# A graph-attention and expert kernel on eight cores: mask 0 requested from ScalarE's queue, parameter work moved out of the attention stage

## The chip, the cores and the metric

The kernel runs on all 8 cores of one Trainium2 chip, one program, each core with its own rows of the graph. The time is that of the slowest core, in microseconds on the device. The engines of a core are TensorE (PE in the profile; PEld is its loading of weights), VectorE (DVE), ScalarE (ACT), GpSimd (POOL) and SyncE (SP, which here only issues transfers); 16 DMA engines move the data.

## The reference

Two residual layers on `x` of shape (8, 1024, 128), with `adj` (8, 1024, 1024) of zeros and ones:

```python
xn = layernorm(x)
h = einsum('bnd,od->bno', xn, W)
e = (h @ a_left)[:, :, None] + (h @ a_right)[:, None, :]
e = where(e > 0, e, 0.2 * e)
e = where(adj == 0, -1e9, e)
x = x + einsum('bij,bjd->bid', softmax(e), h)

xn = layernorm(x)
w = softmax(mean(xn, axis=0) @ Wr + br)               # per node, 8 experts
h = relu(bn1(xn @ W1 + b1))                           # for each expert
h = relu(bn2(h @ W2 + b2))
x = x + sum_over_experts(w * (h @ Wo + bo))
```

`bn1` and `bn2` are batch normalisations with fixed parameters: a scale and a shift for each expert and column, which the kernel works out from `v1, v2, g1, g2, b1, b2, m1, m2, be1, be2`.

## The kernel before

Each core owns 128 of the 1024 nodes for all 8 batches. The order of the instructions on each engine is written out by hand, and semaphores tie the engines together; no planner takes part.

**Transfers.** SyncE issues all of them, on one queue, in a written order: `front` (all small parameters and the first half of batch 0 of `x`, 384 KB), the second half of batch 0 (256 KB), batch 1 (512 KB), the rows of `adj` for batches 0 and 1 (512 KB each), batch 2, mask 2, and so on, with the three weight arrays between them. `adj_t` has three slots, the `x` tiles six.

**Start.** VectorE takes the statistics of W (`W_stats`, `W_mean`) and centres it (`Wc`); TensorE turns it into the score weights, which ScalarE copies (`wr_b`, `Wc_views`). VectorE takes `batch_stats(0)` in two halves (the second waits for the second transfer), and then `node_sums(0)`, eight weighted sums. GpSimd meanwhile works on the normalisation parameters: `bn_t` (variance + eps), the power that gives `bn_s` for the second layer, its product with `g2` (`s2_ready`), then `rstd(0)` (a variance `n_var` and a power `n_rstd`), and the power for the first layer. VectorE does `node_scores(0)` (`r_kept`) and `own_score(0)` (`l_col`) for batch 0; from batch 1 on GpSimd does these. GpSimd's other parameter operations (product, difference, product, sum, negation, 16 columns for both layers) follow `scaled(0)`.

**Attention.** For step s, one per batch: TensorE spreads `r_kept` into two banks by transposes (`row_scores`) and adds the non-edges from `mask`, which ScalarE makes out of `adj` (`non_edges`); ScalarE takes the leaky part (`rising`, tile `slope_part`); VectorE forms `scores`; ScalarE the exponentials (`probs`); TensorE transposes them, ScalarE copies them (`probsT`), TensorE multiplies by the scaled nodes `xs` (`attend`, GpSimd's `scaled`) and projects; VectorE adds the residual (`x1`). Between these VectorE takes statistics and sums for batch s + 2. At s = 3 to 6 the second layer norm of pairs of batches begins (`rstd2` on GpSimd, `normalise`, `tokens`).

**Experts.** There are 16 units: unit k is expert k % 8 on half k // 8 of the tokens. `layer1` is done in three passes on values split into a rounded part and a remainder (`w1_hi`, `w1_lo`, `xT_hi`, `xT_lo`; `fp32r` in the profile). The rounding of W1 is ScalarE's `weights_hi`, in two parts at s = 6, the remainder GpSimd's `weights_lo`. `layer2` is done in one full-precision product (two instructions in the profile) for units outside the list `SPLIT2` and in three passes for units in it: before, units 7 to 14. For a split unit the activations are rounded by ScalarE's `round_a1` and VectorE takes the remainder (`remainder1`). `gate` (VectorE) multiplies by the routing weights, which are known once `logits`, `route_e`, `route` and their transposed copies `route_b` are done; `round_gated` and `remainder2` split the result for `layer3`. `relu1(0)` needs the parameters (`bn_step`), and `second_weights_lo(1)` waits for the route (`route_step`).

## Time and profile before

| | |
|---|---|
| time, median of 3 runs | 99.81 us (99.64 to 99.89) |
| the profiled execution | 99.68 us, span of its slowest core 97.9 us |
| spans of the 8 cores | 97.1 to 97.9 us |
| TensorE busy | 88.0 us, 90% of the span |
| VectorE busy | 75.6 us, 77% |
| ScalarE busy | 74.6 us, 76% |
| GpSimd busy | 53.2 us, 54% |
| moved by the DMA engines | 10.73 MB |

The span runs from the first to the last instruction of a core; the time of the execution is a little longer. A share of the whole span is a mean over stages that have different limits, so the prediction reads it by stretches of time. In a row of the timeline the columns are start, duration, engine, line, operation, what is written from what, and in brackets how long the engine had been idle and what released it. Times are from the span's start.

### The profile page before, as it was taken

How to read it: one execution, taken by the hardware profiler on the slowest of the kernel's cores; microseconds unless marked ns; L12 is line 12 of the kernel's file. 1: busy time of each engine (PE TensorE's matmuls, PEld its weight loads, DVE VectorE, ACT ScalarE, POOL GpSimd, SP SyncE). 2: the span in 40 equal slices, each digit the busy share in tenths (PEclk: the TensorE clock that was granted, in tenths of full speed). 3: DMA queues.
4: the chain of work that ended last, by engine and by line, in shares of the span. 5: the costliest groups of instructions: out<-in, count | busy, mean ns of one | idle time of the engine just before them, and what ended most of it. 6: DMA issues, size and time to landing. Idle time of an engine off the chain costs nothing.

```text
span 97.9 us, 1826 instructions; the slowest of 8 cores (97.1 to 97.9 us)
## 1 busy us (share of the span) xinstructions
PE 88.0 (90%) x521; PEld 71.4 (73%) x521; DVE 75.6 (77%) x285; ACT 74.6 (76%) x132; POOL 53.2 (54%) x71
## 2 busy tenths in 40 slices
PE   3699948898889999999969999999999999999980
PEld 3597847787687998999768867776486788567750
DVE  0437999999999999998378614318498999899970
ACT  5034779978797999899998977899969585979500
POOL 4449799999899888989988854850000000000000
PEclk9999999999999999999999999999999999999999
DMA  2789999999999991000000000000000000200003
GB/s 78 208 289 342 325 318 296 316 308 290 342 186 280 241 290 39 7 0 0 0 0 0 7 0 0 0 0 0 0 0 0 7 0 0 107 7 0 0 0 107
DMA packets 3322, 10.73 MB, mean 110 GB/s; under 512 B 368, under 2 KB 624, under 8 KB 3312
## 3 DMA queue, kind: packets, MB, share of 16 engines
q1 hardware_dynamic: 3312, 10.62, 35.9%
q8 instruction: 4, 0.07, 0.3%
q14 instruction: 6, 0.05, 0.1%
HBM read 10.09 MB, written 0.52 MB: 108 GB/s over the span
## 4 chain that ended last, share of the span: by engine, by line
PE 42%; DVE 34%; ACT 8%; DMA 5%; issue 5%; POOL 2%; SPq 0%; DVEq 0%
DVE y_out L645 11%; DVE n_stats L639 9%; DVE score L679 7%; PE bank L998 6%; DMA front_sb<-x_pairs 5%; PE bank L931 4%; PE bank L981 4%; PE bank L983 4%; PE bank L982 4%; PE bank L1020 2%; ACT slope_part L474 2%; PE bank L1006 2%; PE bank L1017 2%; PE bank L1018 2%; PE bank L1003 2%
## 5 line engine op out<-in xcount | busy, mean ns | idle before, releaser
L931 PE MATMUL bank<-probsT,xs 128*128 128x128 f32 x128 | 16.1, 279 | 1.9 <-ACT probsT L457 1.9
L931 PEld LDWEIGHTS bank<-probsT,xs 128*128 128x128 f32 x128 | 15.0, 192 | 2.8 <-issue 2.7
L645 DVE CUSTOM_DVE_ANT_0 y_out<-front_sb,wr_b 128x128 f32<-128x128 f32 x64 | 16.1, 307 | 0.0
L382 POOL TENSOR_TENSOR xs<-front_sb,n_rstd 128x1024 f32<-128x1024 f32 x8 | 15.2, 1905 | 0.0
L360 POOL TENSOR_TENSOR n_rstd<-n_var,minus_half 128x8 f32<-128x8 f32 x8 | 14.0, 1750 | 0.7
L514 ACT ACTIVATE a<-bank,bn_t,bn_s 128x512 f32<-128x512 f32 x16 | 12.4, 773 | 2.4 <-PE bank L983 2.4
L639 DVE BATCH_NORM_STATS2 n_stats<-front_sb 128x6 f32<-128x256 f32 x32 | 11.6, 409 | 1.6 <-DMA front_sb<-x_pairs 1.6
L891 PE MATMUL bank<-ident,r_kept 128*128 128x128 f32 x64 | 10.0, 284 | 2.4 <-DVE neg_max L679 1.8
L483 ACT ACTIVATE probs<-score,neg_max 128x1024 f32<-128x1024 f32 x8 | 9.3, 1157 | 2.5 <-DVE neg_max L679 2.5
L474 ACT ACTIVATE slope_part<-bank,l_col 128x512 f32<-128x512 f32 x16 | 10.1, 691 | 1.2 <-PE bank L895 1.2
L891 PEld LDWEIGHTS bank<-ident,r_kept 128*128 128x128 f32 x64 | 7.7, 143 | 4.0 <-POOL r_kept L368 2.0
L464 ACT ACTIVATE mask<-adj_t,big 128x1024 bf16<-128x1024 int32 x8 | 9.3, 1163 | 1.1 <-DMA adj_t<-adj 1.1
L761 DVE TENSOR_TENSOR a_lo<-a_g,a_hi 128x512 fp32r<-128x512 f32 x12 | 8.3, 690 | 2.0 <-ACT a_hi L457 1.6
L679 DVE CUSTOM_DVE_ANT_0 score<-bank,slope_part 128x1024 f32<-128x1024 f32 x8 | 9.7, 1213 | 0.1
L457 ACT ACTIVATE a_hi<-a_g 128x512 fp32r<-128x512 f32 x12 | 7.3, 625 | 2.6 <-DVE a_g L739 2.3
L457 ACT ACTIVATE probsT<-bank 128x512 f32<-128x512 f32 x16 | 8.8, 609 | 0.0
L918 PE MATMUL bank<-ident,probs 128*128 128x128 f32 x64 | 8.3, 273 | 0.0
L981 PE MATMUL bank<-xT_hi,w_hi 128*128 128x512 f32 x16 | 8.1, 507 | 0.0
L918 PEld LDWEIGHTS bank<-ident,probs 128*128 128x128 f32 x64 | 7.3, 141 | 0.1
L998 PE MATMUL bank<-a,w_raw 128*128 128x512 f32 x14 | 7.2, 599 | 0.0
L909 PE MATMUL bank<-ident 128*128 128x128 f32 x30 | 5.7, 358 | 1.6 <-POOL ident L345 1.6
L739 DVE SCALAR_TENSOR_TENSOR a_g<-bank,neg_t,route_b 128x512 f32<-128x512 f32 x9 | 6.7, 748 | 0.3 <-issue 0.3
(134 smaller groups left out, 194.8 us busy)
## 6 DMA issues: line engine op xcount, KB each, us to landing
adj_t<-adj SPq DMA_DIRECT2D x8, 512.0 KB, 7.7
front_sb<-x_pairs SPq DMA_DIRECT2D x7, 512.0 KB, 8.9
w_raw<-weights SPq DMA_DIRECT2D x3, 512.0 KB, 7.1
front_sb<-front SPq DMA_DIRECT2D x1, 384.0 KB, 2.9
front_sb<-x_pairs SPq DMA_DIRECT2D x1, 256.0 KB, 5.2
out_T<-y_out SPq DMA_DIRECT2D x1, 256.0 KB, 2.2
out_T<-y_out SPq DMA_DIRECT2D x2, 128.0 KB, 1.9
```

What stands on the lines that cost most here:

```text
L360: tt(n_rstd[:, b % 3], n_var[:, b % 2], minus_half[:, 0:T], ALU.pow).then_inc(n_rstd_ready, 1)
L382: tt(xs[:, b % XS_SLOTS].rearrange("p (t e) d -> p t e d", e=2), pair_view(x_t[:, b % X_SLOTS]), n_rstd[:, b % 3].rearrange("p (t e) -> p ...
L457: return nc.scalar.activation(dst, src, ACT.Copy)
L474: nc.scalar.activation(slope_part[:, b % 2, half(h)], rb[:, half(h)], ACT.Relu, bias=l_col[:, b % 2:b % 2 + 1], scale=1.0 / KEEP).then_inc ...
L514: nc.scalar.activation(a1[:, k % A1_SLOTS], bank[:, k % 2], ACT.Relu, bias=bn_t[:, e:e + 1], scale=bn_s[:, e:e + 1]).then_inc(a1_ready, 1)
L639: last = v.bn_stats(n_stats[:, b % 2, t], x_t[:, b % X_SLOTS, t * 2 * D:(t + 1) * 2 * D])
L645: return v.tensor_tensor_reduce(products, pair_view(x_t[:, b % X_SLOTS])[:, t // 2, t % 2], weights, 1.0, 0.0, ALU.mult, ALU.add, out)
L679: v.tensor_tensor_reduce(score[:, b % 2], rb, slope_part[:, b % 2], -(1.0 - SLOPE), 3e38, ALU.add, ALU.min, neg_max[:, b % 2:b % 2 + 1]).t ...
L891: mm(rb[:, t * P:(t + 1) * P], r_kept[:, b % 2, t:t + 1].to_broadcast([P, P]), ident[:], start=(t % 4 == 0), stop=False, is_transpose=True)
L918: last = nc.tensor.transpose(bank[:, 2 + h, t * P:(t + 1) * P], probs[:, b % 2, q * P:(q + 1) * P], ident[:])
L931: last = mm(attT_ps, xs[:, b % XS_SLOTS, t], probsT[:, b % 2, t * P:(t + 1) * P], start=(t == 0), stop=(t == T - 1))
L998: mm(bank[:, 2 + k % 2], w_raw[:, 1, e * P:(e + 1) * P], a1[:, k % A1_SLOTS], start=True, stop=True).then_inc(z2_ready, 1)
```

## The change

- Transfers: `adj` of batch 0 is no longer in SyncE's order; ScalarE issues it as its first instruction, on its own queue. `mask_ready` now counts two for batch 0, whose mask is made and used in halves.
- GpSimd: the power for the first layer stands ahead of `rstd(0)`; `node_scores` and `own_score` of batch 0 are GpSimd's; the parameter operations after `scaled(0)` are gone from there. Those of the first layer (eight columns) follow `weights_lo(0)`, those of the second layer are VectorE's new `second_shifts`, ahead of the second half of batch 0's statistics. `weights_lo(1)` follows the sums of the tokens, and `second_weights_lo(1)` waits for gate 3.
- The rounding of W1 is VectorE's at s = 6, in one instruction, in place of ScalarE's two.
- `SPLIT2` is units 4 to 14. The rounding of units 4 and 5 is VectorE's, ahead of the gates; that of unit 6 ScalarE's.
- TensorE transposes the route ahead of `layer2(4)`, and ScalarE copies it ahead of `relu2(4)`; `relu2(5)` comes directly after `relu1(6)`.

```diff
-        SPLIT2 = list(range(7, LAST))
+        SPLIT2 = list(range(4, LAST))
...
-                    sp.wait_ge(mask_ready, b - ADJ_SLOTS + 1)
+                    sp.wait_ge(mask_ready, b - ADJ_SLOTS + 2)
...
             load_x(1)
-            load_adj(0)
             load_adj(1)
...
             def weights_lo(part):
-                pool.wait_ge(w_hi_ready, part + 1)
+                pool.wait_ge(w_hi_ready, 1)
...
             tt(bn_s[:, E:], bn_s[:, E:], pair[1][:, E:], ALU.mult).then_inc(s2_ready, 1)
-            rstd(0)
-
             tt(bn_s[:, 0:E], bn_t[:, 0:E], minus_half[:, 0:E], ALU.pow).then_inc(bn_step, 1)
-            rstd(1)
-            node_scores(1)
-            own_score(1)
+            for b in range(2):
+                rstd(b)
+                node_scores(b)
+                own_score(b)
             scaled(0)
-            pool.wait_ge(bn_step, 3)
-            tt(bn_s[:, 0:E], bn_s[:, 0:E], pair[1][:, 0:E], ALU.mult).then_inc(bn_step, 1)
-            tt(bn_t[:], pair[2], pair[3], ALU.subtract).then_inc(bn_step, 1)
-            pool.wait_ge(bn_step, 5)
-            pool.wait_ge(s2_ready, 1)
-            tt(bn_t[:], bn_t[:], bn_s[:], ALU.mult).then_inc(bn_step, 1)
-            pool.wait_ge(bn_step, 6)
-            tt(bn_t[:], bn_t[:], pair[4], ALU.add).then_inc(bn_step, 1)
-            pool.wait_ge(bn_step, 7)
-            nc.gpsimd.tensor_scalar(neg_t2[:], bn_t[:, E:], -1.0, 1.0, ALU.mult, ALU.mult).then_inc(bn_step, 1)
...
             weights_lo(0)
+            pool.wait_ge(bn_step, 3)
+            tt(bn_s[:, 0:E], bn_s[:, 0:E], pair[1][:, 0:E], ALU.mult).then_inc(bn_step, 1)
+            tt(bn_t[:, 0:E], pair[2][:, 0:E], pair[3][:, 0:E], ALU.subtract).then_inc(bn_step, 1)
+            pool.wait_ge(bn_step, 5)
+            tt(bn_t[:, 0:E], bn_t[:, 0:E], bn_s[:, 0:E], ALU.mult).then_inc(bn_step, 1)
+            pool.wait_ge(bn_step, 6)
+            tt(bn_t[:, 0:E], bn_t[:, 0:E], pair[4][:, 0:E], ALU.add).then_inc(bn_step, 1)
             rstd2(2)
-            weights_lo(1)
...
+            weights_lo(1)
             second_weights_lo(0)
             rstd2(3)
...
-            pool.wait_ge(route_step, 2)
+            pool.wait_ge(gate_ready, 4)
             second_weights_lo(1)
...
+                for cols in ([half(0), half(1)] if b == 0 else [slice(0, N)]):
+                    nc.scalar.activation(mask[:, b % 2, cols], adj_t[:, b % ADJ_SLOTS, cols], ACT.Relu, bias=big[:, 0:1],
+                                         scale=-MASKED).then_inc(mask_ready, 1)
...
+            act.dma_start(adj_t[:, 0], adj[0]).then_inc(adj_loaded[0], 16)
             act.wait_ge(wr_psum, 1)
...
-                if s == B - 2:
-                    weights_hi(0)
...
-                    act.wait_ge(bn_step, 8)
+                    act.wait_ge(bn_step, 7)
+                    act.wait_ge(t2_step, 3)
...
-                if s == B - 2:
-                    weights_hi(1)
...
-            relu2(4)
             act.wait_ge(rtb_psum, 1)
             copy(route_b[:, 0:4].rearrange("p e f -> p (e f)"), bank[:, 4]).then_inc(rtb_ready, 1)
             act.wait_ge(rtb_psum, 2)
             copy(route_b[:, 4:8].rearrange("p e f -> p (e f)"), bank[:, 5]).then_inc(rtb_ready, 1)
+            relu2(4)
...
+            def second_shifts():
+
+                dve.wait_ge(bn_step, 2)
+                v.tensor_tensor(bn_t[:, E:], pair[2][:, E:], pair[3][:, E:], ALU.subtract).then_inc(t2_step, 1)
+                dve.wait_ge(t2_step, 1)
+                dve.wait_ge(s2_ready, 1)
+                v.tensor_tensor(bn_t[:, E:], bn_t[:, E:], bn_s[:, E:], ALU.mult).then_inc(t2_step, 1)
+                dve.wait_ge(t2_step, 2)
+                v.tensor_tensor(bn_t[:, E:], bn_t[:, E:], pair[4][:, E:], ALU.add).then_inc(t2_step, 1)
+                dve.wait_ge(t2_step, 3)
+                v.tensor_scalar(neg_t2[:], bn_t[:, E:], -1.0, None, ALU.mult).then_inc(t2_step, 1)
...
+            def weights_hi():
+                dve.wait_ge(w_loaded[0], 16)
+                v.tensor_copy(w1_hi[:], w_raw[:, 0]).then_inc(w_hi_ready, 1)
...
+            def round_a1(k):
+                j = SPLIT2.index(k)
+                dve.wait_ge(a1_ready, k + 1)
+                v.tensor_copy(a1_hi[:, j % 2], a1[:, k % A1_SLOTS]).then_inc(a1_hi_ready, 1)
...
             v.tensor_scalar(Wc[:], W_sb, W_mean[:, 0:1], None, ALU.subtract).then_inc(W_step, 1)
+            second_shifts()
             batch_stats(0, range(TP // 2, TP))
...
             node_sums(0, range(T))
-            node_scores(0)
             dve.wait_ge(Wc_ready, 1)
             own_sum(0)
-            own_score(0)
             batch_stats(1)
...
                     tokens_lo(s - 6)
+                if s == 6:
+                    weights_hi()
...
+            for k in (4, 5):
+                round_a1(k)
+                remainder1(k)
+            dve.wait_ge(t2_step, 4)
             for k in range(LAST):
                 gate(k)
+                if k == 3:
+                    remainder1(6)
...
-            layer2(4)
-
             pe.wait_ge(route_step, 2)
             pe.wait_ge(xlo_ready, B // 2)
             for e in range(E):
                 last = nc.tensor.transpose(bank[:, 4 + e // 4, (e % 4) * P:(e % 4 + 1) * P], route[:, e:e + 1].to_broadcast([P, P]), ident[:])
                 if e % 4 == 3:
                     last.then_inc(rtb_psum, 1)
+            layer2(4)
```

## Rows read from the trace of the kernel before

**Rows 1.** Windows, core 0: length, busy (count) of PE, PEld, DVE, ACT, POOL, clock, DMA share, GB/s.
```profile
9.50:40.00 30.50, 27.07 (x210) 24.01 (x211) 30.29 (x163) 26.86 (x45) 27.20 (x37) 1.00 0.89 264
50.00:94.00 44.00, 43.87 (x207) 32.30 (x207) 32.82 (x62) 34.91 (x63) 11.12 (x12) 1.00 0.02 7
63.50:70.80 7.30, 7.30 (x30) 4.36 (x29) 3.58 (x7) 7.07 (x12) 1.26 (x1) 1.00 0.00 0
```

**Rows 2.** Span and granted clock of a core.
```profile
core 3: 97.1 us, clock 1.000
```

**Rows 3.** Timeline of core 3, VectorE.
```profile
5.86 0.75 DVE L639 BATCH_NORM_STATS2 n_stats<-front_sb 128x6 f32<-128x256 f32 x2 [0.99 <-DMA front_sb<-x_pairs]
```

**Rows 4.** Timeline of core 1, GpSimd.
```profile
4.42 0.21 POOL L405 TENSOR_SCALAR bn_t<-front_sb 128x16 f32<-128x16 f32 x1 [2.49 <-DMA front_sb<-front]
```

**Rows 5.** Timeline of core 0, the start until the first scores.
```profile
1.63 0.42 SPq L300 DMA_DIRECT2D front_sb<-x_pairs  x1
...
3.68 0.21 POOL L405 TENSOR_SCALAR bn_t<-front_sb 128x16 f32<-128x16 f32 x1 [1.74 <-DMA front_sb<-front]
3.97 1.66 POOL L407 TENSOR_TENSOR bn_s<-bn_t,minus_half 128x8 f32<-128x8 f32 x1
...
6.42 0.75 DVE L639 BATCH_NORM_STATS2 n_stats<-front_sb 128x6 f32<-128x256 f32 x2 [1.59 <-DMA front_sb<-x_pairs]
...
7.26 0.20 POOL L350 TENSOR_SCALAR n_var<-n_stats 128x8 f32<-128x8 f32 x1 [1.35 <-DVE n_stats L639]
...
7.55 1.76 POOL L360 TENSOR_TENSOR n_rstd<-n_var,minus_half 128x8 f32<-128x8 f32 x1
...
9.35 0.17 DVE L672 TENSOR_TENSOR r_kept<-r_raw,n_rstd 128x8 f32<-128x8 f32 x1 [0.46 <-POOL n_rstd L360]
...
9.78 1.15 ACT L464 ACTIVATE mask<-adj_t,big 128x1024 bf16<-128x1024 int32 x1 [1.07 <-DMA adj_t<-adj]
9.89 1.40 DVE L639 BATCH_NORM_STATS2 n_stats<-front_sb 128x6 f32<-128x256 f32 x4
...
11.54 1.26 ACT L474 ACTIVATE slope_part<-bank,l_col 128x512 f32<-128x512 f32 x2 [0.62 <-PE bank L895]
...
13.13 1.21 DVE L679 CUSTOM_DVE_ANT_0 score<-bank,slope_part 128x1024 f32<-128x1024 f32 x1
```

**Rows 6.** Windows, core 0, first transfers: the last two columns are DMA share, GB/s.
```profile
1.50:3.50 2.00, 1.90 (x9) 1.91 (x10) 0.00 (x0) 0.50 (x1) 0.35 (x2) 1.00 0.72 205
3.50:6.50 3.00, 2.22 (x10) 1.84 (x10) 1.28 (x6) 0.42 (x2) 2.07 (x3) 1.00 0.83 254
```

**Rows 7.** DMA issues of the first 3 us: count, KB, us from issue to landing.
```profile
front_sb<-x_pairs SPq DMA_DIRECT2D x1, 512.0 KB, 6.6
front_sb<-front SPq DMA_DIRECT2D x1, 384.0 KB, 2.9
front_sb<-x_pairs SPq DMA_DIRECT2D x1, 256.0 KB, 5.2
```

**Rows 8.** Timeline of core 0, around the last attention steps.
```profile
47.34 0.65 ACT L457 ACTIVATE w_hi<-w_raw 128x512 fp32r<-128x512 f32 x1
...
48.05 0.35 DVE L689 SCALAR_TENSOR_TENSOR x<-bank,row_rcp,front_sb 128x128 f32<-128x128 f32 x1 [1.99 <-PE bank L939]
...
49.17 1.22 DVE L679 CUSTOM_DVE_ANT_0 score<-bank,slope_part 128x1024 f32<-128x1024 f32 x1
...
49.77 2.02 PE L931 MATMUL bank<-probsT,xs 128*128 128x128 f32 x16 [0.74 <-ACT probsT L457]
...
55.33 0.68 DVE L745 CAST wo_hi<-w_raw 128x1024 fp32r<-128x1024 f32 x1
```

**Rows 9.** Chain that ended last, core 0: start, us, what.
```profile
70.04 0.86 PE bank L998 x2
...
76.36 0.23 PE bank L1003
```

**Rows 10.** Timeline of core 0, VectorE after the first four gates.
```profile
70.35 0.69 DVE L761 TENSOR_TENSOR a_lo<-a_g,a_hi 128x512 fp32r<-128x512 f32 x1 [1.29 <-ACT a_hi L457]
```

More of the change, by code:

```diff
@@ L65, in gat_moe @@
         prm = small[:, D + 2 + 2 * E:D + 2 + 12 * E]
+        pair = [prm[:, 2 * E * i:2 * E * (i + 1)] for i in range(5)]
         bo_T = small[:, D + 2 + 12 * E:D + 2 + 13 * E]
@@ L165, in gat_moe @@
         bn_step = sem("bn_step")
+        t2_step = sem("t2_step")
         w_hi_ready = sem("w_hi_ready")
@@ L401, in _ @@
             nc.gpsimd.tensor_scalar(neg_ident[:], ident[:], -1.0, 1.0, ALU.mult, ALU.mult).then_inc(neg_ident_ready, 1)
-            pair = [prm[:, 2 * E * i:2 * E * (i + 1)] for i in range(5)]
             pool.wait_ge(front_loaded, 16)
@@ L463, in non_edges @@
                     act.wait_ge(rb_psum, 2 * b - 2)
-                nc.scalar.activation(mask[:, b % 2], adj_t[:, b % ADJ_SLOTS], ACT.Relu, bias=big[:, 0:1],
-                                     scale=-MASKED).then_inc(mask_ready, 1)
+                for cols in ([half(0), half(1)] if b == 0 else [slice(0, N)]):
+                    nc.scalar.activation(mask[:, b % 2, cols], adj_t[:, b % ADJ_SLOTS, cols], ACT.Relu, bias=big[:, 0:1],
+                                         scale=-MASKED).then_inc(mask_ready, 1)
             def rising(b):
@@ L521, in relu2 @@
                 nc.scalar.activation(a2[:, k], bank[:, 2 + k % 2], ACT.Relu, bias=bn_t[:, E + e:E + e + 1]).then_inc(a2_ready, 1)
-            def weights_hi(part):
-                act.wait_ge(w_loaded[0], 16)
-                copy(w1_hi[:, half(part)], w_raw[:, 0, half(part)]).then_inc(w_hi_ready, 1)
             def second_weights_hi():
@@ L611, in _ @@
                 relu1(tick)
+                if tick == 6:
+                    relu2(5)
                 if tick in SPLIT2:
@@ L616, in _ @@
                         round_gated(k)
-                if tick == 6:
-                    relu2(5)
                 if tick == 8:
@@ L661, in own_sum @@
                 dot(b, 0, wl_b, xw_one[:], l_raw[:, b:b + 1]).then_inc(lw_ready, 1)
-            def own_score(b):
-                dve.wait_ge(lw_ready, b + 1)
-                dve.wait_ge(n_rstd_ready, b + 1)
-                v.tensor_scalar(l_col[:, b % 2:b % 2 + 1], l_raw[:, b:b + 1], n_rstd[:, b % 3, 0:1], None, ALU.mult).then_inc(l_ready, 1)
-            def node_scores(b):
-                dve.wait_ge(n_rstd_ready, b + 1)
-                dve.wait_ge(r_raw_ready, b + 1)
-                v.tensor_tensor(r_kept[:, b % 2], r_raw[:, b % 2], n_rstd[:, b % 3], ALU.mult).then_inc(r_ready, 1)
+            def second_shifts():
[8 more added lines that the diff above has]
+                v.tensor_scalar(neg_t2[:], bn_t[:, E:], -1.0, None, ALU.mult).then_inc(t2_step, 1)
             def scores(b):
@@ L900, in row_scores @@
                     pe.wait_ge(neg_ident_ready, 1)
-                pe.wait_ge(mask_ready, b + 1)
+                pe.wait_ge(mask_ready, b + 2 if b >= 1 else 1)
                 non_edges(0)
@@ L904, in row_scores @@
                     rows(1)
+                else:
+                    pe.wait_ge(mask_ready, 2)
                 non_edges(1)
@@ L1054, in output_shifts @@
                 pe.wait_ge(w_loaded[2], 16)
-                pe.wait_ge(bn_step, 8)
+                pe.wait_ge(t2_step, 3)
                 pe.wait_ge(attT_ready, 3 + part)
```

## The prediction

> **What bounds the kernel now.** I read the stretches first [rows 1]: from 9.5 to 40 us VectorE is busy for 30.29 of 30.50 us, so the attention stage is VectorE's queue and nothing else; from 50 to 94 us TensorE is, for 43.87 of 44.00. What starts late in one of these queues ends late. In between lie two hand-overs: the start (until the first `scores`), where VectorE waits for data, and 40 to 50 us, where ScalarE is the bound.
>
> Then I compared the cores. Core 3's span is 97.1 us [rows 2], that of core 0, the slowest, 97.9. Its statistics of the second half of batch 0 start at 5.86 us [rows 3], those of core 0 at 6.42 us [rows 5]: 0.56 us at the start come out as 0.8 us at the end. So a delay of the first tiles is not absorbed later. I call the start of these statistics S (6.42) and the landing of `front` L (3.63 on core 0, 4.37 on core 1, each 0.05 us ahead of GpSimd's first parameter operation, at 3.68 and 4.42) [rows 4, 5].
>
> **The start, without the moved transfer.** Before, on core 0 [rows 5]: `n_var` starts at S + 0.84 = 7.26, `n_rstd` at 7.55 for 1.76, VectorE stands until `r_kept` at 9.35, ScalarE's `slope_part` runs 11.54 to 12.80, and `scores(0)` starts at 13.13, because VectorE itself is busy until then.
>
> Two things change. The power of the first-layer scales (1.66 us, the row at 3.97) now stands ahead of `rstd(0)`. GpSimd is free at L + 0.05 + 0.29 + 1.74 (operation and hand-over, 3.97 to 5.71) + 0.20 + 1.70, about L + 4.0. So `n_var` starts at V = the later of L + 4.0 and S + 0.84. From V: 0.29, `n_rstd` 1.76, `r_kept` now on GpSimd 0.05 after it, then 3.45 from the start of `r_kept` to the end of `slope_part` (9.35 to 12.80), less about 0.1 since the transposes no longer meet a mask that is ready only at 10.93, plus 0.1 to `scores(0)`: V + 5.55. The half masks, each about half of 1.15 us, end long before the transposes; in two pieces they cost ScalarE some 0.1 us more, in idle time.
>
> VectorE no longer waits for `n_rstd`: it goes from its sums straight to batch 1. From S it needs 2.47 for the rest of the statistics and the eight sums (to 8.89, where its 0.46 of idle begins), 0.24 for `own_sum`, and 3.24 for batch 1 (9.89 to 13.13): S + 5.95. GpSimd's chain, at least S + 6.39, therefore decides. Before it was S + 6.71. The gain is 0.3 us where S rules. On core 0, with L + 4.0 = 7.65, it gives 13.2: no gain. On core 1, with L = 4.37, V is 8.37 and `scores(0)` 13.9: some 0.8 us late.
>
> The four small operations of `second_shifts` (about 0.2 us each, like `r_kept`) stand ahead of the second half of batch 0's statistics. They wait for the scale at L + 2.3, and end at about L + 2.9 = 6.55: 0.1 us behind S, or nothing if S moves. Taken off GpSimd at 15.7 to 17.5 us, they and the first-layer half free 1.8 us of an engine that VectorE doesn't wait for there: zero.
>
> **The moved transfer.** This is the large term. Before, what is asked for first arrives first: `front` (384 KB) in 2.9 us, the half of batch 0 (256 KB) in 5.2, batch 1 (512 KB) in 6.6, each from its issue [rows 7]. The engines are busy at 0.72 in 1.5 to 3.5 us and 0.83 in 3.5 to 6.5 us, at 205 and 254 GB/s [rows 6]. That is 0.41 + 0.76 = 1.17 MB by 6.5 us, about `front`, the half batch and batch 1 together. Mask 0, 0.52 MB, is now asked for beside `front`. Whatever the order between two queues, it stands ahead of the half batch, where nothing but `front` stood. The half batch then has the same bytes ahead of it, itself included, as batch 1 had, and that landed at 1.63 + 6.6 = 8.2 us [rows 5, 7]. By the rate, 0.52 MB at 254 GB/s is 2.1 us, which would be 8.4. Against that, the engines have some idle share to give. I take S = 7.9, +1.5. Bounds: 0 (the idle share takes it all) and +2.1; the value stands near the upper end because batch 1's landing is a row and the idle share only a possibility.
>
> With S = 7.9 GpSimd's chain gives 7.9 + 6.39 = 14.3 against 13.13: **+1.2 us**. If `front` itself is interleaved with the mask, 0.90 MB must land: 0.41 by 3.5 us and 0.49 at 254 GB/s, L = 5.4, V = 9.4, `scores(0)` at 14.95: +1.8. That is the upper bound. The early mask gives back only the 0.1 us counted above.
>
> By the Trainium skill, *DMA: Bandwidth & Descriptors*, section *Queues, rings and completion order*, the queues of SyncE and ScalarE are rings on the same 16 engines, served in turn a packet at a time; section *Rules for kernel authors* says that spreading transfers over SyncE and ScalarE doesn't help bandwidth. By that rule the second queue brings none, as the sum has it; if it did bring its own, the start term would be near zero. The busy shares of 0.72 and 0.83 agree with the rule; no row of before has a second data queue.
>
> **Between 40 and 75 us.** ScalarE loses the two castings of W1 (0.65 us busy, 0.52 until the next) [rows 8]. The first frees `slope_part(7)` by 0.5 us, but `scores(7)` at 49.17 stands behind the residual at 48.05 and its statistics on VectorE, and does not move. Without both, the copies of the transposed probabilities and so TensorE's attention product of batch 6 start 0.45 us earlier. VectorE takes the cast in one piece at about 46.1 (0.68 as for Wo [rows 8]), in its idle time ahead of 48.05: zero; without that cover it would cost 0.7. GpSimd's four first-layer parameter operations, about 0.3 us each with their waits (0.20 busy for the same width at 7.26 [rows 5]), come behind `weights_lo(0)` and end near 51.0; `relu1(0)` waits for them, at 52.1. They push `rstd2(2)` and VectorE's `normalise(2)` by some 0.4 us; TensorE has `layer1(1)` to do before it wants those tokens. So TensorE runs 0.45 ahead from its product at 49.77 on [rows 8].
>
> Units 4 to 6 of layer 2 in three passes of 0.23 instead of two that take 0.86 together [rows 9] save 0.16 each: 0.5 us of TensorE. But ScalarE is busy for 7.07 of 7.30 us between 63.5 and 70.8 [rows 1], and gets one more rounding (0.55 us), that of unit 6; this eats the 0.45. The rounded activations of gate 2 then come at the same 70.3 us as before, and VectorE's stall of 1.29 ends there [rows 10]. VectorE's own new work (rounding and remainders of units 4 and 5, about 2 us; the remainder of unit 6, 0.6) lies in its 2.3 us of waiting for the route and in this stall: zero. Later ScalarE is free earlier for gate 4 and VectorE's remainder of gate 4 no longer waits for it, so I put TensorE about **0.3 us** ahead at unit 8, and the rest follows. Bounds: a gain of 0.95 (0.45 + 0.5, nothing eaten) and a loss of 0.3 (GpSimd's longer queue of 1.2 us makes `rstd2(3)` late).
>
> **Sum.** The profiled execution took 99.68 us for a span of 97.9 (1.8 lie around it); the median of the three is 0.13 more. +1.2 - 0.3 = +0.9, and 0.1 for the cores on which `front` lands late: **100.8 us**.
>
> **Rivals.**
> - *The mask's transfer is nearly hidden.* For: a share of 0.28 idle in 1.5 to 3.5 us. Against: the bytes ahead of the half batch still double. Then the power ahead of `rstd(0)` decides on the cores like core 1: +0.8 - 0.3, of which the slowest core shows about +0.4: 100.2. Chance 0.16.
> - *Faster.* The place is the end of the attention stage and ScalarE's queue at 63.5 to 70.8 us: if those give the 0.95 and the start costs no more than 0.3, it is 99.2. It decides once the half batch lands before 7.0 us on all cores. For: VectorE's waits at 48 and 58 us are real. Against: the 7.07 of 7.30 us on ScalarE. Chance 0.14.
> - *`front` is interleaved with the mask.* +1.8 - 0.3, and on cores with L already at 4.37 up to 0.7 more on the start: 101.5. Chance 0.14.
> - *The forecast*, S between 7.4 and 8.4: 0.56, its own range 100.3 to 101.2.
>
> Less than 0.3% (0.3 us) can't be told from no change here. Slower: the forecast, the interleaved case and half of the hidden one, 0.78. Same: the other half, 0.08. Faster: 0.14. The range leaves out most of the faster case and the end of the interleaved one: 99.5 to 101.7.
>
> **What would show it.** In the changed kernel's profile: the half batch lands at 7.5 to 8.4 us; `n_var` starts then + 0.84, or at L + 4.0; `scores(0)` at about 14.3; VectorE has no gap from there to the last batch's statistics; the cast of W1 on VectorE lies ahead of a residual that still waits; TensorE's attention product of batch 6 starts 0.45 us earlier against `scores(0)` than before; the stall of VectorE ahead of gate 2's remainder is shorter by the new remainder. Wrong it would be made by a half batch that lands before 7 us, or by ScalarE being idle after 64 us.

## The result, and the profile after

The changed kernel takes **101.33 us** (median of four runs: 100.52, 100.96, 101.70 and 108.9; a disturbance made the last one long, the ratio leaves it out, and without it the median is 100.96) against 99.75 us for the kernel before: ratio **1.0134** [1.0097, 1.0171]. The profiled execution is the one of 101.70 us, at the upper end of the range that was forecast; its span is 99.9 us. So the kernel is slower by 1.3%, as forecast (100.8, range 99.5 to 101.7). The two terms of the sum, however, were both too small, a third that stood at zero was a gain, and these errors partly cancel.

Spans of the cores after (they were 97.1 to 97.9 before, [rows 2]):

```profile
core: us from the first to the last instruction, mean granted TensorE clock
core 0: 99.0 us, clock 0.999
...
core 6: 97.3 us, clock 1.000
core 7: 99.9 us, clock 0.999
```

The cores now lie 2.6 us apart, where they lay 0.8 us apart. The timeline of core 0 at the start, which answers to [rows 5]; columns are start, duration, engine, line, operation, and in brackets the idle time and what ended it:

```profile
0.72 0.40 ACTq L542 DMA_DIRECT2D adj_t<-adj  x1
0.73 0.38 SPq L313 DMA_DIRECT2D front_sb<-front  x1
...
6.69 0.29 DVE L791 BATCH_NORM_STATS2 W_stats<-front_sb 128x6 f32<-128x128 f32 x1 [6.69 <-DMA front_sb<-front]
6.74 0.21 POOL L405 TENSOR_SCALAR bn_t<-front_sb 128x16 f32<-128x16 f32 x1 [4.80 <-DMA front_sb<-front]
...
7.94 0.79 PE L1075 MATMUL bank<-Wc,front_sb 128*128 128x128 f32 x2 [3.84 <-DVE Wc L797]
...
9.48 0.17 DVE L664 TENSOR_SCALAR neg_t<-bn_t 128x8 f32<-128x8 f32 x1
9.56 0.75 DVE L630 BATCH_NORM_STATS2 n_stats<-front_sb 128x6 f32<-128x256 f32 x2
10.65 0.34 POOL L351 TENSOR_SCALAR n_var<-n_stats 128x8 f32<-128x8 f32 x1
11.07 1.78 POOL L361 TENSOR_TENSOR n_rstd<-n_var,minus_half 128x8 f32<-128x8 f32 x1
...
12.93 0.20 POOL L369 TENSOR_TENSOR r_kept<-r_raw,n_rstd 128x8 f32<-128x8 f32 x1
...
15.68 1.27 ACT L471 ACTIVATE slope_part<-bank,l_col 128x512 f32<-128x512 f32 x2 [2.69 <-PE bank L903]
...
16.98 1.23 DVE L671 CUSTOM_DVE_ANT_0 score<-bank,slope_part 128x1024 f32<-128x1024 f32 x1 [1.52 <-ACT slope_part L471]
```

The first row that uses `front` stands at 6.69 us in place of 3.63: `front` is 3 us late. On the eight cores it lands at 6.1 to 7.8 us (3.6 to 4.4 before), on core 7, the slowest, at 7.64. Everything down to `scores(0)` hangs on it. The DMA issues of the page of core 7 (KB of one, us from issue to landing), against [rows 7]:

```profile
adj_t<-adj ACTq DMA_DIRECT2D x1, 512.0 KB, 7.1
front_sb<-front SPq DMA_DIRECT2D x1, 384.0 KB, 6.9
front_sb<-x_pairs SPq DMA_DIRECT2D x1, 256.0 KB, 7.3
```

And the same windows as [rows 6] (duration, busy us of PE, PEld, DVE, ACT and POOL, then clock, DMA share, GB/s), for core 0:

```profile
1.50:3.50 2.00, 1.90 (x9) 1.90 (x10) 0.00 (x0) 0.94 (x1) 0.35 (x2) 1.00 0.82 246
3.50:6.50 3.00, 0.60 (x3) 0.30 (x2) 0.00 (x0) 0.00 (x0) 0.00 (x0) 1.00 1.01 290
```

The second queue did fill the idle share: 0.82 and 1.01 in place of 0.72 and 0.83, 246 and 290 GB/s in place of 205 and 254. It bought bytes and sold the landing of what was needed first: from 3.5 to 6.5 us VectorE, ScalarE and GpSimd do nothing (0.00 each; VectorE had 1.28 there before).

**Where the time goes on core 0.** `scores(0)` starts 3.85 us later (16.98 against 13.13). `scores(7)` is only 2.14 us later (51.31 against 49.17), and the last output tile 1.23 (95.89 against 94.66). So 1.71 us come back between the first and the last scores, and 0.91 behind them. (Core 0 is not the slowest any more. On core 7, which is, `scores(0)` starts 4.90 us later, 17.92 against 13.02, and the span grows by 2.3, from 97.6 to 99.9.) Of the 1.71, 1.55 come in one place: from `scores(1)` to `scores(2)` it was 6.25 us, now it is 4.70. In the kernel before, this stood there:

```profile
19.84 1.90 POOL L382 TENSOR_TENSOR xs<-front_sb,n_rstd 128x1024 f32<-128x1024 f32 x1
...
20.05 1.83 DVE L645 CUSTOM_DVE_ANT_0 y_out<-front_sb,wr_b 128x128 f32<-128x128 f32 x1
...
21.82 0.28 DVE L645 CUSTOM_DVE_ANT_0 y_out<-front_sb,wr_b 128x128 f32<-128x128 f32 x1
```

One of VectorE's weighted sums (two inputs in SBUF) took 1.83 us where its 63 sisters take about 0.28. It began while GpSimd's `xs` ran, and ended at 21.88, 0.14 us after it. VectorE was counted as busy all the while, so neither its share nor its waits show a stall; only the mean of the group does (307 ns before, 283 after). These are the sums of batch 3 behind `scores(1)`, and `xs` is GpSimd's `scaled(1)`, called `xs(1)` from here on. After, the same instructions read:

```profile
19.61 0.20 POOL L351 TENSOR_SCALAR n_var<-n_stats 128x8 f32<-128x8 f32 x1 [1.67 <-DVE n_stats L630]
...
22.04 1.92 POOL L383 TENSOR_TENSOR xs<-front_sb,n_rstd 128x1024 f32<-128x1024 f32 x1
...
23.89 0.27 DVE L636 CUSTOM_DVE_ANT_0 y_out<-front_sb,wr_b 128x128 f32<-128x128 f32 x1
...
24.09 0.30 DVE L636 CUSTOM_DVE_ANT_0 y_out<-front_sb,wr_b 128x128 f32<-128x128 f32 x1
```

Without the parameter operations GpSimd is ahead: it even waits 1.67 us for VectorE's statistics of batch 2. So `xs(1)` begins 0.67 us after `scores(1)` (at 21.37) in place of 2.31, and ends at 23.96, just as VectorE comes to the sums.

### The profile page after: what moved, and what is told of

The parts are those of the page before. It is cut to its first block, busy times and chain, and to the rows that moved or that the text cites. A ratio compares the mean times of both kernels' runs of the same rounds, so it can differ in the third digit from the quotient of the medians.

```text
span 99.9 us, 1846 instructions; the slowest of 8 cores (97.3 to 99.9 us)
## 1 busy us (share of the span) xinstructions
PE 88.0 (88%) x524; PEld 73.1 (73%) x524; DVE 77.3 (77%) x293; ACT 74.2 (74%) x132; POOL 53.8 (54%) x72
## 4 chain that ended last, share of the span: by engine, by line
PE 34%; DVE 30%; ACT 10%; issue 9%; DMA 7%; POOL 6%; DVEq 0%; ACTq 0%
DVE y_out L636 8%; DVE score L671 7%; DMA front_sb<-front 7%; DVE n_stats L630 7%; PE bank L941 4%; ACT slope_part L471 4%; PE bank L1008 4%; PE bank L991 3%; PE bank L993 3%; PE bank L992 3%; DVE a_g L731 2%; PE bank L899 2%; PE bank L1030 2%; PE bank L1013 2%; PE bank L1016 2%
## 5 line engine op out<-in xcount | busy, mean ns | idle before, releaser
L383 POOL TENSOR_TENSOR xs<-front_sb,n_rstd 128x1024 f32<-128x1024 f32 x8 | 15.7, 1965 | 0.2 <-issue 0.2
L636 DVE CUSTOM_DVE_ANT_0 y_out<-front_sb,wr_b 128x128 f32<-128x128 f32 x64 | 14.5, 283 | 0.0
L899 PE MATMUL bank<-ident,r_kept 128*128 128x128 f32 x64 | 10.4, 293 | 1.1 <-POOL r_kept L369 0.8
L461 ACT ACTIVATE mask<-adj_t,big 128x1024 bf16<-128x1024 int32 (+1 forms) x9 | 9.4, 1059 | 0.0
L754 DVE TENSOR_TENSOR a_lo<-a,a_hi 128x512 fp32r<-128x512 f32 x11 | 7.6, 690 | 0.2 <-ACT a_hi L453 0.2
L919 PE MATMUL bank<-ident 128*128 128x128 f32 x30 | 6.2, 381 | 1.6 <-POOL ident L346 1.6
L919 PEld LDWEIGHTS bank<-ident 128*128 128x128 f32 x30 | 6.0, 293 | 2.0 <-POOL ident L346 1.6
```

The source lines that it names most:

```text
L383: tt(xs[:, b % XS_SLOTS].rearrange("p (t e) d -> p t e d", e=2), pair_view(x_t[:, b % X_SLOTS]), n_rstd[:, b % 3].rearrange("p (t e) -> p ...
L636: return v.tensor_tensor_reduce(products, pair_view(x_t[:, b % X_SLOTS])[:, t // 2, t % 2], weights, 1.0, 0.0, ALU.mult, ALU.add, out)
L899: mm(rb[:, t * P:(t + 1) * P], r_kept[:, b % 2, t:t + 1].to_broadcast([P, P]), ident[:], start=(t % 4 == 0), stop=False, is_transpose=True)
L919: mm(bank[:, 5, 0:P], ident[:], ident[:], start=True, stop=True)
```

## The experiments

Ratios are to the kernel before, run on the same chip, with the 95% interval. "Landing" is that of `front`, on the eight cores of the profiled execution.

**1. Everything of the change but the queue** (in the changed kernel):

```
-            act.dma_start(adj_t[:, 0], adj[0]).then_inc(adj_loaded[0], 16)
...
             load_x(1)
+            load_adj(0)
             load_adj(1)
```

> The changed kernel with mask 0 back in SyncE's order behind batch 1; everything else of the change stays, the half masks too. Theory A (the late arrival of the parameters costs about 3 to 4 us at the start, and the rest of the change is worth some 2.5 us: one 1.55 us stall of VectorE behind GpSimd, and 0.9 us behind the attention stage): front lands at 3.6 to 4.4 us, the first scores at 13.2 to 13.9, and the time is 97.1 to 97.9 us. Rival B (the gains after the start exist only because everything started late, so that other engines caught up): the time is 99.3 to 99.9 us, as my prediction's -0.3 had it.

Measured: **98.25 us**, 0.983 [0.9779, 0.9882]. `front` lands at 3.8 to 4.7 us, `scores(0)` starts at 13.36 to 14.20. The time lies just above the range of theory A and well below that of its rival. The parameter and order part alone gains 1.7%, which the queue more than takes back.

**2. The queue alone** (in the kernel before).

```
             load_x(1)
-            load_adj(0)
             load_adj(1)
...
+            act.dma_start(adj_t[:, 0], adj[0]).then_inc(adj_loaded[0], 16)
             act.wait_ge(wr_psum, 1)
```

> The kernel before with one edit: mask 0 is requested by ScalarE at once. Theory A: front lands at 6 to 7.9 us in place of 3.6 to 4.4, the first scores start 2 us or more later, nothing gives that back, and the time is 102 us or more (101.7 to 104). My prediction's size (+1.2 at the start): 101.0. Rival B (slack later in the kernel absorbs a late start): 100 to 101.

Measured: **102.6 us**, 1.0281 [1.0255, 1.0307]. `front` lands at 6.3 to 7.7 us. The long interval from `scores(1)` to `scores(2)` is still there (19.44 to 25.70, 6.26 us). The product with experiment 1, 0.983 x 1.0281 = 1.0106, lies in the interval of the whole change: the parts add up.

**3. The same queue, used once `front` is in** (changed kernel):

```
+            act.wait_ge(front_loaded, 16)
             act.dma_start(adj_t[:, 0], adj[0]).then_inc(adj_loaded[0], 16)
```

> The changed kernel, in which ScalarE waits for the front transfer before it requests mask 0, still on its own queue. Theory A (what costs is that the mask shares the engines with front): front lands at 3.6 to 4.4 us as before; the half of batch 0 is held up by up to 1.5 us, so the time is 0.3 to 1.3 us over the version with mask 0 on SyncE's queue, 97.5 to 99. If a second queue as such is the trouble (setting it up, or its first transfer), it stays near 101.

Measured: **101.76 us**, 1.0209 [1.0176, 1.0242]: a miss. `front` was in time again, but the mask was not. Timeline of core 7:

```profile
4.51 0.38 ACTq L543 DMA_DIRECT2D adj_t<-adj  x1
4.57 0.21 POOL L405 TENSOR_SCALAR bn_t<-front_sb 128x16 f32<-128x16 f32 x1 [2.63 <-DMA front_sb<-front]
...
14.21 1.33 ACT L461 ACTIVATE mask<-adj_t,big 128x512 bf16<-128x512 int32 x2 [4.61 <-DMA adj_t<-adj]
```

The mask took 9.6 us from its issue (8.5 to 10.4 on the eight cores). Asked for at 3.7 to 4.5 us, its first packet moves only 3.6 to 4.2 us later, where it was 1.6 to 2.0 in the changed kernel; from then on, at about 8 us, its packets and those that SyncE had asked for take turns. Why the first one is so late is open. A queue of its own gave the mask no way past SyncE's transfers, and `scores(0)` went to 15.5 to 17.2 us. One thing came on top: while TensorE stood for the mask (2.1 us on core 0), the granted clock fell to 0.50 on five of the eight cores, and rose again at 16 to 20 us. Core 0, same columns as before:

```profile
14.00:16.00 2.00, 1.98 (x7) 1.46 (x8) 0.00 (x0) 1.78 (x4) 1.57 (x1) 0.50 0.39 98
```

So the 101.76 us are not the price of the late mask alone.

**4. The parameter block alone, moved one batch on** (kernel before; GpSimd's parameter operations behind `scaled(1)` in place of `scaled(0)`):

```
             scaled(0)
-            pool.wait_ge(bn_step, 3)
-            tt(bn_s[:, 0:E], bn_s[:, 0:E], pair[1][:, 0:E], ALU.mult).then_inc(bn_step, 1)
...
             for b in range(2, B + 1):
...
                 scaled(b - 1)
+                if b == 2:
+                    pool.wait_ge(bn_step, 3)
+                    tt(bn_s[:, 0:E], bn_s[:, 0:E], pair[1][:, 0:E], ALU.mult).then_inc(bn_step, 1)
...
```

> The kernel before with one edit: GpSimd's parameter operations (1.8 us) stand behind scaled(1) in place of behind scaled(0). GpSimd's work is the same, VectorE is not touched. Theory A (VectorE's weighted sum at 20.05 us took 1.83 us in place of 0.28 because GpSimd's scaled(1) had started 0.2 us ahead of it and held what both read through): scaled(1) starts 1.8 us earlier, the long sum is gone, and the time is 98.0 to 98.8 us. Rival (the long sum has another reason, a late transfer or the profile): 99.5 to 99.9 us, and the long sum is still there.

Measured: **99.92 us**, 1.0015 [0.9993, 1.0038], no change. The stall moved with the block, to `xs(2)`, on all eight cores:

```profile
23.91 1.91 POOL L382 TENSOR_TENSOR xs<-front_sb,n_rstd 128x1024 f32<-128x1024 f32 x1
...
24.40 1.56 DVE L646 CUSTOM_DVE_ANT_0 y_out<-front_sb,wr_b 128x128 f32<-128x128 f32 x1
```

Again the sum ends 0.14 us after `xs` (25.96 against 25.82). The mechanism holds; what I took for a gain was only a shift.

**5. The block back in its old place** (experiment 1 with all parameter operations behind `scaled(0)` again, and no `second_shifts`; the waits go back to `bn_step`):

```
             scaled(0)
+            pool.wait_ge(bn_step, 3)
+            tt(bn_s[:, 0:E], bn_s[:, 0:E], pair[1][:, 0:E], ALU.mult).then_inc(bn_step, 1)
...
             weights_lo(0)
-            pool.wait_ge(bn_step, 3)
...
-            second_shifts()
             batch_stats(0, range(TP // 2, TP))
```

> The version with mask 0 on SyncE's queue (98.25 us), with the whole parameter block back on GpSimd behind scaled(0), as before the change (VectorE's second_shifts and the block behind weights_lo(0) are gone). Theory A (a weighted sum that VectorE begins after GpSimd began scaled(b) stands until that is done): scaled(1) starts about 1.2 us later, at 19.7 us in place of 18.5 on core 0, a weighted sum of 1.2 to 1.6 us is back, and the time rises by 1.0 to 1.5 us to 99.2 to 99.8. Rival (the long sum of before had to do with ScalarE, TensorE or transfers at that moment, or with the start): no sum over 0.4 us, and 98.0 to 98.5 us.

Measured: **98.28 us**, 0.9855 [0.9839, 0.9872], as experiment 1: the rival's time, but theory A's long sum is back. Two cores of this one run tell why. Core 0 still meets `xs(1)`:

```profile
18.91 1.91 POOL L384 TENSOR_TENSOR xs<-front_sb,n_rstd 128x1024 f32<-128x1024 f32 x1
...
19.69 1.27 DVE L638 CUSTOM_DVE_ANT_0 y_out<-front_sb,wr_b 128x128 f32<-128x128 f32 x1
```

but its `scores(0)` was early (12.78). Core 5, whose `scores(0)` came 1.75 us later (14.53), does not:

```profile
19.60 1.91 POOL L384 TENSOR_TENSOR xs<-front_sb,n_rstd 128x1024 f32<-128x1024 f32 x1
...
21.44 0.27 DVE L638 CUSTOM_DVE_ANT_0 y_out<-front_sb,wr_b 128x128 f32<-128x128 f32 x1
```

With the block back, a sum stands for 1.05 to 1.27 us on five of the eight cores (0, 1, 2, 6, 7), and the middle core's `scores(7)` starts at 48.5 us in place of 47.8 in experiment 1. So the block's place does cost these cores some 0.75 us. The time doesn't show it, because the slowest core is another: core 5, whose TensorE spread `r_kept` slowly (1.97 us, see below), so that its VectorE came late enough to find `xs(1)` nearly over. In both experiments the slowest core is one of this kind, with no stall. What counts is GpSimd's lead on VectorE, and the block's place is one of the things that set it.

**6. No further split units** (experiment 1 with `SPLIT2` from 7 on, and without the roundings and remainders that VectorE took for 4 to 6).

```
-        SPLIT2 = list(range(4, LAST))
+        SPLIT2 = list(range(7, LAST))
...
-            for k in (4, 5):
-                round_a1(k)
-                remainder1(k)
```

> The version with mask 0 on SyncE's queue (98.25 us), with only units 7 to 14 of the second layer split, as before. Theory A (the three split units give TensorE 0.5 us and that reaches the end): 98.6 to 98.8 us. Rival, the step of my prediction (ScalarE's one rounding more eats what they give): 98.1 to 98.4 us.

Measured: **98.69 us**, 0.99 [0.9884, 0.9915]. From `scores(7)` to the last output core 0 takes 44.85 us, against 44.61 in experiment 1 and 45.49 before: the three units in three passes are worth 0.24 there (0.26 to 0.31 on the other cores).

**7. W1's rounding back on ScalarE** (experiment 1 with `weights_hi` as before).

```
+                if s == B - 2:
+                    weights_hi(0)
                 if s + 1 < B:
                     rising(s + 1)
...
-                if s == 6:
-                    weights_hi()
```

> The version with mask 0 on SyncE's queue (98.25 us), with W1's rounding back on ScalarE in two parts. Theory A (it makes TensorE's attention product of batch 6 start 0.4 us earlier against scores(7), and that reaches the end): 98.5 to 98.8 us, the product again 0.6 us behind scores(7). Rival (eaten by ScalarE's queue at the start of the expert stage): 98.1 to 98.4 us.

Measured: **98.91 us**, 0.9924 [0.9909, 0.994]; 44.93 us behind `scores(7)`, so this is worth 0.32 there, and 0.12 ahead of it (`scores(6)` to `scores(7)` 4.88 us against 4.76). TensorE's attention product of batch 6 starts 0.60 us behind `scores(7)` (49.60 against 49.00), in experiment 1 only 0.22 (47.95 against 47.73).

**8. The power behind batch 0's products** (experiment 1):

```
-            tt(bn_s[:, 0:E], bn_t[:, 0:E], minus_half[:, 0:E], ALU.pow).then_inc(bn_step, 1)
             for b in range(2):
                 rstd(b)
                 node_scores(b)
                 own_score(b)
+                if b == 0:
+                    tt(bn_s[:, 0:E], bn_t[:, 0:E], minus_half[:, 0:E], ALU.pow).then_inc(bn_step, 1)
```

> The version with mask 0 on SyncE's queue (98.25 us), with the power of the first-layer scales behind the products of batch 0 in place of ahead of rstd(0). Theory A (n_var starts at the later of L + 4.0 and S + 0.84, and the first decides on most cores): n_var starts at 6.9 to 7.4 us in place of 7.8 to 8.7, the first scores up to 0.8 us earlier (less where mask 0 lands late), and the time is 97.4 to 98.0 us. Rival (mask 0 or VectorE's sums decide): 98.1 to 98.4 us.

Measured: **97.89 us**, 0.9816 [0.9799, 0.9833], the fastest median here, though its interval lies inside that of experiment 1. `n_var` starts 3.66 us after `bn_t` in place of 3.91, and now waits for VectorE's statistics, which `second_shifts` holds back. Core 0:

```profile
7.36 0.17 DVE L665 TENSOR_SCALAR neg_t<-bn_t 128x8 f32<-128x8 f32 x1
7.44 0.75 DVE L631 BATCH_NORM_STATS2 n_stats<-front_sb 128x6 f32<-128x256 f32 x2
8.28 0.20 POOL L352 TENSOR_SCALAR n_var<-n_stats 128x8 f32<-128x8 f32 x1 [1.43 <-DVE n_stats L631]
```

So there were two chains of nearly one length behind `front`; taking one away gives 0.25 us, and then the other holds. And GpSimd loses its lead. The power now stands between its products of batch 0 and its work for batch 1, so on six of the eight cores `xs(0)` begins 1.0 to 1.4 us behind `scores(0)` in place of 0.2 or less. There a sum of batch 2 stands behind `xs(0)`: it takes 0.58 to 1.01 us, and `scores(1)` comes 4.7 to 5.1 us after `scores(0)` in place of 4.4.

**9. Mask 0 ahead of batch 1** (experiment 8, two lines of SyncE's order exchanged), since mask 0 is late on several cores in experiment 8.

```
+            load_adj(0)
             load_x(1)
-            load_adj(0)
             load_adj(1)
```

> The version with mask 0 on SyncE's queue and the power later (97.89 us), with mask 0 requested ahead of batch 1 in SyncE's order. Where mask 0 landed at 9.7 to 10.9 us and held ScalarE's half masks, it lands near 8.2 us. Theory A (mask 0 was the last to come for the first scores on most cores): first scores 0.3 to 0.7 us earlier, 97.2 to 97.6 us. Rival (batch 1, now about 1.5 us later, holds VectorE's sums ahead of the first scores in its place): 97.9 to 98.6 us.

Measured: **98.11 us**, 0.9852 [0.9803, 0.9902]: no gain. Where mask 0 was late, batch 1 is now. Core 7:

```profile
10.60 1.41 DVE L631 BATCH_NORM_STATS2 n_stats<-front_sb 128x6 f32<-128x256 f32 x4 [1.27 <-DMA front_sb<-x_pairs]
```

**10. The changed kernel with the power later** (the edit of experiment 8 in the changed kernel).

> The changed kernel as it is (101.33 us), with the power of the first-layer scales behind the products of batch 0. Theory A (n_var waits for L + 4.0, since front is so late that VectorE's statistics are done before; without the power only L + 2.3 and the statistics at about L + 3.7 count): n_var some 0.3 us earlier against front, 100.8 to 101.2 us. Rival (the power costs its whole 1.7 us): 99.6 to 100.

Measured: **101.33 us**, 1.0186 [1.0147, 1.0225]: no gain. `n_var` starts again 3.66 us after `bn_t` in place of 3.91, and `front` lands at 6.1 to 7.9. But on seven of the eight cores a sum now stands behind `xs(0)`, for 0.79 to 1.02 us, and `scores(1)` comes up to 5.1 us after `scores(0)` in place of 4.4. Core 3, the slowest with core 4:

```profile
18.15 1.91 POOL L383 TENSOR_TENSOR xs<-front_sb,n_rstd 128x1024 f32<-128x1024 f32 x1
...
19.20 1.00 DVE L637 CUSTOM_DVE_ANT_0 y_out<-front_sb,wr_b 128x128 f32<-128x128 f32 x1
```

The later power gives 0.25 us at `n_var` and takes 0.7 with this sum.

**11. Half of mask 0 on ScalarE's queue** (changed kernel, the other half on SyncE behind batch 1, each half with its own semaphore).

```
-            act.dma_start(adj_t[:, 0], adj[0]).then_inc(adj_loaded[0], 16)
+            act.dma_start(adj_t[:, 0, half(0)], adj[0][:, half(0)]).then_inc(adj_half, 16)
...
             load_x(1)
+            sp.dma_start(adj_t[:, 0, half(1)], adj[0][:, half(1)]).then_inc(adj_loaded[0], 16)
```

> The changed kernel, in which ScalarE requests only half of mask 0 at once (0.26 MB); SyncE requests the other half behind batch 1. Theory A (front is late by the bytes that share the engines with it): front lands about half as late, 5.2 to 5.9 us in place of 6.2 to 7.9, and the time is 99.5 to 100.3 us. Rival (a second queue beside SyncE's costs front its 3 us whatever it carries): front still at 6.2 to 7.9 us, 101 us or more.

Measured: **101.46 us**, 1.0189 [1.0153, 1.0225]; `front` lands at 5.8 to 7.5 us, hardly better than with the whole mask. Is it then the queue as such? The last run asks that.

**12. 32 KB on ScalarE's queue** (experiment 8 with one more transfer):

```
+            act.dma_start(scratch[:], adj[0][:, 0:64]).then_inc(scratch_loaded, 16)
             act.wait_ge(wr_psum, 1)
```

> The fastest version so far (mask 0 back on SyncE's queue, power of the first-layer scales later; 97.89 us, front landing at 3.8 to 4.7 us) with one addition: ScalarE issues, as its first instruction, a transfer of 32 KB (64 columns of the mask of batch 0) into a tile that nothing reads. Half of the mask on ScalarE's queue cost front as much as the whole. Theory: it is the second queue as such, whatever it carries. Then front lands at 5.9 to 7.6 us, scores of batch 0 start at about 15 to 17, and the time is 100.5 to 101.5 us. Rival: it goes by what the second queue carries, and half a mask was already enough to give the full delay. Then 32 KB move front by at most 0.4 us (32 KB at the 205 GB/s of the first stretch is 0.16) and the time stays at 97.7 to 98.4 us. In between (front at 4.8 to 5.8 us, 98.5 to 100.3 us) both have a share.

Measured: **98.53 us**, 0.9883 [0.9845, 0.992], against 0.9816 [0.9799, 0.9833] for the same kernel without it. Neither theory alone, but the case in between, where both have a share: `front` is 0.7 us late, not 3, yet more than four times what 32 KB at 205 GB/s take. Core 7:

```profile
5.40 0.21 POOL L408 TENSOR_SCALAR bn_t<-front_sb 128x16 f32<-128x16 f32 x1 [3.47 <-DMA front_sb<-front]
```

What tells it apart is finer than the one landing time. `front` arrives in 16 parts, one for each DMA engine, and the kernel waits for the last. From the landing records of each run (middle of the 16 parts and last of them, the median over eight cores, range of the last in brackets, us):

| on ScalarE's queue | middle part | last part |
|---|---|---|
| nothing, kernel before | 3.82 | 4.08 (3.60 to 4.40) |
| nothing, experiment 8 | 3.81 | 4.17 (3.91 to 4.55) |
| 32 KB, experiment 12 | 4.02 | 4.85 (4.05 to 5.32) |
| 0.26 MB, experiment 11 | 4.88 | 6.83 (5.79 to 7.51) |
| 0.52 MB, changed kernel | 5.83 | 7.24 (6.10 to 7.82) |

The middle part goes by bytes: +1.07 for 0.26 MB and +2.02 for 0.52 MB against experiment 8, 243 and 257 GB/s, the rate of [rows 6]. The last part adds the spread of the engines: 0.36 us without a second queue, 0.83, 1.95 and 1.41 with one. The other runs fit: 0.26 to 0.46 in all in which nothing else is asked for beside `front`, 1.47 and 1.14 in experiments 2 and 10. Both act, the bytes and a spread that comes with the second queue at each of the three sizes; that is why half the bytes cost nearly as much as all. Why the engines drift apart is open.

By the Trainium skill, *DMA: Bandwidth & Descriptors*, section *Queues, rings and completion order*, every DMA engine takes packets in turn from the queues that have work for it. The records agree: on core 0 of the changed kernel 104 packets of the mask (4 KB each as the profile counts them, 128 in all) start between 2.0 and 4.5 us, and 104 of `front` (3 KB each, 128 in all). So the two are interleaved packet for packet, not byte for byte, and `front` waits for nearly all of the mask.

## Why the prediction came out, step by step

**The direction was right, and the total within the range** (forecast +0.9 us for the profiled execution; measured +2.0 there, +1.1 on core 0's span, +1.2 between the medians without the disturbed run); **the terms were not.** On core 0: start +3.85 in place of +1.2; the attention stage -1.71 in place of 0; what follows -0.91 in place of -0.3.

- **The landing of `front`: the failed step.** I let the queues be served so that the mask stood ahead of the half batch, and took S = 7.9 as what decides. The half batch did land about where I said, at 1.16 + 6.4 = 7.56 us on core 0 and 8.46 on core 7 (7.1 to 8.8 on all eight, forecast 7.5 to 8.4), but nothing waited for it: its statistics start at 9.0 to 10.7, behind what `front` holds up. And `front` itself was interleaved, which I had as a rival with a chance of 0.14 and L = 5.4. My 5.4 is near what the middle part does (5.83); I had left out that a transfer is there when the slowest of 16 parts is, 1.4 us after it. L was 6.1 to 7.8, above what I gave as the upper bound. Experiment 2 puts this term at 2.8% by itself.
- **From `front` to the statistics: right.** V = L + 4.0 was forecast; L + 3.96 is measured (0.05 to the row of `bn_t`, then 3.91) on every core of the changed kernel and, to 0.01, of experiment 1. `second_shifts` were to end at L + 2.9; the statistics follow at 9.56 = L + 2.87. The power ahead of `rstd(0)` was named as what decides when `front` is late; experiments 8 and 10 show that it costs 0.25 us at `n_var`, no more, since VectorE's chain stands right behind, and that moving it brings a new stall.
- **From `n_var` to `scores(0)`: 5.55 forecast, two values measured.** On cores 1, 3, 4, 5 and 6 it is 5.23 us, on cores 0, 2 and 7 it is 6.32. The difference is TensorE's eight transposes of `r_kept`, 1.09 us on the first and 1.97 on the others, and the mask's products behind them, 0.59 against 1.06: on these three cores TensorE still runs at about half its rate, though the column of the granted clock says 1.00. One product of the mask takes 0.63 us there and 0.38 on the others; in experiment 3 it took 0.59 to 0.63 where the granted clock was 0.50, so the duration is that of the lower of the two levels. Core 0 and, behind it, core 1:

```profile
13.18 1.97 PE L899 MATMUL bank<-ident,r_kept 128*128 128x128 f32 x8 [0.77 <-POOL r_kept L369]
14.95 1.06 PE L903 MATMUL bank<-mask,neg_ident 128*128 128x512 bf16 x2
```

```profile
13.95 1.09 PE L899 MATMUL bank<-ident,r_kept 128*128 128x128 f32 x8 [1.10 <-POOL r_kept L369]
14.87 0.59 PE L903 MATMUL bank<-mask,neg_ident 128*128 128x512 bf16 x2
```

```profile
12.00:14.00 2.00, 1.23 (x6) 0.94 (x6) 2.00 (x11) 0.99 (x2) 1.49 (x5) 1.00 0.88 320
```

  (the last is core 0's window of 12 to 14 us; its third column from the end is the clock.) TensorE of core 0 had stood for 3.84 us (the row at 7.94) where it stood 0.78 before, but this wait doesn't tell the cores apart: core 1 had stood for 4.61. In experiment 1, with waits of 1.0 to 1.9 us, cores 5 and 7 are slow in the same way, so it is not a price of the moved transfer either. The slowest core, 7, is one of the three, and 1.09 us of its `scores(0)` is this. I had the 1.49 of core 0 before in my 3.45 and did not ask which rate it was.
- **The parameter operations off GpSimd: "zero" was wrong in its reason.** I read 30.29 of 30.50 us busy as a queue that nothing can shorten. 1.55 us of this were one sum held by GpSimd's `xs`. That gain was in the kernel and not in my sum. It comes from GpSimd being ahead when VectorE reaches the sums, and the block's place is only a part of that: experiment 4 shows that the block moved by one batch takes the stall along (1.0015 [0.9993, 1.0038]), experiment 5 that putting it back brings the stall back on five cores and leaves the slowest, and so the time, as it was. The Trainium skill has this rule: *SBUF — State Buffer*, section *Who interferes with whom*, says that a VectorE instruction with two SBUF inputs and a GpSimd instruction that reads SBUF share a read port as an exclusive lock, which whoever starts first holds for its whole instruction. The rows agree (1.83, 1.56 and 1.27 us, each sum ending 0.14 us after GpSimd's; all 54 long sums in the traces of the fourteen kernels end 0.14 to 0.15 us after it).
- **W1's rounding on VectorE: right in kind, wrong in size.** It took 1.18 us, not 0.68, and the residual behind it still waited:

```profile
46.81 4.22 POOL L383 TENSOR_TENSOR xs<-front_sb,n_rstd 128x1024 f32<-128x1024 f32 x2
...
48.09 1.18 DVE L737 CAST w_hi<-w_raw 128x1024 fp32r<-128x1024 f32 x1
50.33 0.35 DVE L681 SCALAR_TENSOR_TENSOR x<-bank,row_rcp,front_sb 128x128 f32<-128x128 f32 x1 [1.06 <-PE bank L949]
```

  The rows show the pattern of the long sums. The GpSimd row is `xs(6)` and `xs(7)`, one behind the other: `xs(6)` ends at 48.72, and the cast, begun inside it, ends 0.55 us later, at 49.27. In turn `xs(7)` takes 2.36 us in place of 1.90. It is so in all 80 traces that have this cast on VectorE. The 0.68 of [rows 8] was a cast that had begun ahead of GpSimd's instruction; where Wo's cast begins inside GpSimd's `w_lo`, in experiments 5 and 7, it takes 1.26 to 1.34 too. I took the price from a row without asking what GpSimd did beside it. It lies in idle time, as said. TensorE's product behind `scores(7)` came 0.38 us sooner after it (0.22 against 0.60), near the 0.45 forecast.
- **"ScalarE's new rounding eats the 0.45": wrong.** ScalarE is nearly as full as it was. This is core 0 in the stretch of [rows 1], moved by the 2.14 us by which `scores(7)` is later:

```profile
65.64:72.94 7.30, 7.30 (x35) 5.28 (x34) 6.18 (x12) 6.97 (x12) 1.68 (x1) 1.00 0.00 0
```

  ScalarE has 6.97 us in place of 7.07, and the gain arrives all the same: it is 0.91 in all, near the upper bound of 0.95 that I gave. Of it 0.32 are from W1 (experiment 7) and 0.24 from the units (experiment 6; forecast 0.5 before anything eats it). The other 0.35 no run separates; the new order of the route and of GpSimd's later work are the changes left for it. The stall ahead of gate 2's remainder went from 1.29 us [rows 10] to 1.05 on core 0:

```profile
72.28 0.69 DVE L762 TENSOR_TENSOR a_lo<-a_g,a_hi 128x512 fp32r<-128x512 f32 x1 [1.05 <-ACT a_hi L453]
```


Had L been right and nothing else, my own formula would have given V + 5.55 = 7.64 + 3.96 + 5.55 = 17.15 for `scores(0)` on core 7, against 13.02 before: 4.1 us slower, and with -0.3 a forecast of about 103.5, outside the range. That the total came out is luck: a missed loss and two missed gains were of nearly one size.

## What to carry to other kernels

A transfer that is asked for at once on a second queue is not free when the first thing that the kernel needs is on its way: it takes its bytes out of that one's rate, and widens the gap between the first and the last of its 16 parts. Ask what must land first, and ask for nothing beside it. Asking on the second queue once it has landed was no better here (experiment 3): what is asked for late takes its turn with all that is already asked for. Of the places tried for mask 0, SyncE's own queue was the best (experiments 1, 8 and 9).

An engine that is busy for 99% of a stretch can still be standing: compare single durations of one repeated instruction with their group's mean, and look at what GpSimd does beside the long one. Whatever moves on GpSimd's queue moves the places where the two meet, as experiments 4, 8 and 10 show.

Where two chains behind one event have nearly one length, price both before taking one away.

## What the runs showed of the hardware that was not expected

- 32 KB on a second queue moved the last of the 16 parts of `front` from 4.17 to 4.85 us, and the whole kernel from 97.89 to 98.53 us.
- A 512 KB transfer asked for at 3.7 to 4.5 us on an otherwise empty queue took 8.5 to 10.4 us, where the same one asked for at 0.72 us took 5.6 to 7.3.
- The same eight transposes took 1.97 or 1.09 us on different cores of one execution, with the granted clock at 1.00 in both. Which cores get which, no run here explains: core 1 and core 7 of the changed kernel reach them at 13.95 and 14.13.
- A sum or a cast of VectorE that GpSimd holds is shown as busy for the time in which it is held: up to 1.84 us for a sum of 0.28, and 1.18 for a cast of 0.68. GpSimd's instruction is held as well, 2.36 in place of 1.90 us.
